# Token layer: values stationary in the probability products, four heads in four column groups, and a new order of gathers and place marks

## What was changed

In the products of probabilities and values, the values of one head (128 x 32: 16 values, a one, 15 zeros) become stationary and the turned probabilities (102 columns) move. Four heads stand in four groups of 32 columns of the array and write four groups of partitions. The products are now issued in two halves of four heads each, the second at the end of the turn. Their result is turned the other way round, so ScalarE copies it (`copy_oT`), and TensorE turns it back by two transposes (`turn_sums`) in the next turn, ahead of the division by the sums. All four rectifications of the feed-forward go to ScalarE (two of four were VectorE's). On GpSimd six gathers (four before) stand ahead of the second norm's inverse roots, and the shift of x follows behind that point in another order. On VectorE, place marks for heads 4 to 7 are made in one block ahead of `normalize_2`, and those for heads 0 to 3 of the next sequence at the end of the turn; before, they were spread over the turn in pairs.

```diff
-        v1 = two("v1", [P, LT, H0, HD0 + 1])
+        v1 = two("v1", [P, LT, H0, 2 * HD0])
-        probsT = sb("probsT", [P, 2, LT, TOP])
+        probsT = sb("probsT", [P, H0, LT, TOP])
+        oT = sb("oT", [P, 2, TOP])
...
                     if following is not None:
                         take_columns(following)
-                        gather(following, range(4))
+                        gather(following, range(6))
+                    if b is not None:
+                        shift_x(b)
                     if f is not None:
                         inverse_root(2 * f + 1)
                         gain_shift_2(f)
-                    if following is not None:
-                        gather(following, range(4, 6))
-                    if b is not None:
-                        shift_x(b)
                     if following is not None:
                         gather(following, range(6, H0))
...
-                def sum_values(i, m):
-                    u, h = i % 2, HEADS[m]
-                    if m == 0:
+                def sum_values(i, half):
+                    u = i % 2
+                    if half == 0:
                         pe.wait_ge(v_ready, i + 1)
                         if i >= 2:
                             pe.wait_ge(h1T_ready, i - 1)
-                    pe.wait_ge(probsT_ready, H0 * i + m + 1)
+                    pe.wait_ge(probsT_ready, H0 * i + HALF_HEADS * (half + 1))
                     for t in range(LT):
-                        ins = nc.tensor.matmul(sums_bank[u][0:TOP, h * (HD0 + 1):(h + 1) * (HD0 + 1)],
-                                               probsT[:, m % 2, t, :], v1[u][:, t, h, :],
-                                               start=(t == 0), stop=(t == LT - 1))
+                        for j in range(HALF_HEADS):
+                            ins = nc.tensor.matmul(
+                                sums_bank[u][2 * HD0 * j:2 * HD0 * (j + 1), TOP * half:TOP * (half + 1)],
+                                v1[u][:, t, 2 * j + half, :], probsT[:, HALF_HEADS * half + j, t, :],
+                                start=(t == 0), stop=(t == LT - 1), skip_group_check=True)
+                            if t == LT - 1:
+                                ins.then_inc(oT_done, 1)
+
+                def turn_sums(i):
+                    pe.wait_ge(oT_ready, i + 1)
+                    for half in range(2):
+                        lo = 2 * TOP + P * half
+                        ins = nc.tensor.transpose(sums_bank[i % 2][0:TOP, lo:lo + P], oT[:, half, :],
+                                                  keep.ident[:, :])
                     ins.then_inc(o_done, 1)
...
@@ TensorE's turn
                     if b is not None:
                         score(b, 0)
+                    if o is not None:
+                        turn_sums(o)
                     if f is not None:
                         down(f)
-                    if b is not None:
-                        turn_probs(b, 0)
                     if n is not None:
                         project_keys(n)
                     if b is not None:
-                        sum_values(b, 0)
-                        turn_probs(b, 1)
+                        turn_probs(b, 0)
                     if o is not None:
                         place_outputs(o)
                     if b is not None:
-                        sum_values(b, 1)
+                        turn_probs(b, 1)
                         score(b, 1)
                         turn_probs(b, 2)
...
                     if o is not None:
                         project_out(o)
                     if b is not None:
-                        sum_values(b, 3)
+                        sum_values(b, 0)
                         turn_probs(b, 4)
...
                     if b is not None:
-                        sum_values(b, 5)
                         turn_probs(b, 6)
+                    if n is not None:
+                        turn_queries(n, b, f)
+                    if b is not None:
+                        turn_probs(b, 7)
                     if o is not None:
                         turn_h1(o)
-                    if n is not None:
-                        turn_queries(n, b, f)
-                    if b is not None:
-                        sum_values(b, 6)
-                    if o is not None:
-                        up(o, (0, 1))
-                    if b is not None:
-                        turn_probs(b, 7)
-                    if o is not None:
-                        up(o, (2, 3))
                     if f is not None:
                         turn_pooled(f)
-                    if b is not None:
-                        sum_values(b, 7)
+                    if o is not None:
+                        up(o)
+                    if b is not None:
+                        sum_values(b, 1)
...
+                def copy_oT(i):
+                    act.wait_ge(oT_done, H0 * (i + 1))
+                    nc.scalar.copy(oT[:, :, :].rearrange("p g r -> p (g r)"),
+                                   sums_bank[i % 2][:, 0:2 * TOP]).then_inc(oT_ready, 1)
...
@@ VectorE's turn
-                    if o is not None:
-                        divide(o)
                     if b is not None:
                         for m in range(HALF_HEADS):
                             least_score(b, m)
                     if o is not None:
+                        divide(o)
                         split(o)
                     if f is not None:
                         add_h1(f)
                         statistics(f, 2 * f + 1)
                     if b is not None:
-                        mark_place(b, 0)
-                        mark_place(b, 1)
+                        for h in range(HALF_HEADS, H0):
+                            mark_place(b, h)
                     if f is not None:
                         normalize_2(f)
                     if o is not None:
                         add_mean(o)
                     if b is not None:
-                        mark_place(b, 2)
-                        mark_place(b, 3)
                         for m in range(HALF_HEADS, H0):
                             least_score(b, m)
-                        mark_place(b, 4)
-                        mark_place(b, 5)
                     if o is not None:
                         add_x(o)
                         statistics(o, 2 * o)
                     if n is not None:
                         shift_v(n)
-                    if b is not None:
-                        mark_place(b, 6)
                     if o is not None:
                         normalize_1(o)
-                    if b is not None:
-                        mark_place(b, 7)
                     if f is not None:
                         pool_pairs(f)
                     if n is not None:
                         spread_queries(n)
-                    if o is not None:
-                        rectify(o, 1)
-                        rectify(o, 3)
+                        for h in range(HALF_HEADS):
+                            mark_place(n, h)
```

More of the change, by code:

```diff
@@ L328, in token_layer @@
         scores_done = [sem(f"scores_done{j}") for j in range(4)]
-        low_ready, probs_ready, probs_turned, probsT_ready, o_done = map(
-            sem, ("low_ready", "probs_ready", "probs_turned", "probsT_ready", "o_done"))
+        low_ready, probs_ready, probs_turned, probsT_ready, oT_done, oT_ready, o_done = map(
+            sem, ("low_ready", "probs_ready", "probs_turned", "probsT_ready", "oT_done", "oT_ready", "o_done"))
         inverse_ready, o_scaled, o_centred, part0_ready, rest_ready, part1_ready, parts_ready = map(
@@ L339, in token_layer @@
         h1_ready, h1_turned, h1T_ready, h1_shifted = map(sem, ("h1_ready", "h1_turned", "h1T_ready", "h1_shifted"))
-        ff_done, ff_act, ff_dve, y_done, z2_ready = map(sem, ("ff_done", "ff_act", "ff_dve", "y_done", "z2_ready"))
+        ff_done, ff_ready, y_done, z2_ready = map(sem, ("ff_done", "ff_ready", "y_done", "z2_ready"))
         fused_ready, fused_turned, fusedT_ready = map(sem, ("fused_ready", "fused_turned", "fusedT_ready"))
@@ L356, in token_layer @@
         ALL_WEIGHTS = 16 * len(loads)
-        CONSTS = 9
+        CONSTS = 11
         HEADS = (0, 2, 4, 6, 1, 3, 5, 7)
@@ L391, in _ @@
                     nc.gpsimd.memset(v1[u][:, :, :, HD0:HD0 + 1], 1.0).then_inc(const, 1)
+                    nc.gpsimd.memset(v1[u][:, :, :, HD0 + 1:], 0.0).then_inc(const, 1)
                 nc.gpsimd.memset(fusedT[:, 0:L + 2:L + 1], 0.0).then_inc(const, 1)
@@ L395, in _ @@
                 nc.gpsimd.memset(head_mask[:, :], -(float(HD0) ** -0.5)).then_inc(const, 1)
-                pool.wait_ge(const, 7)
+                pool.wait_ge(const, 9)
                 nc.gpsimd.affine_select(out=head_mask[:, :], in_=head_mask[:, :], compare_op=ALU.is_ge,
@@ L400, in _ @@
                                         channel_multiplier=1).then_inc(const, 1)
-                pool.wait_ge(const, 8)
```

(66 more changed lines are left out.)

## What the kernel has to compute

```python
k_top = max(1, int(L * TOP_FRAC))                  # 102 of 512
q_norm = jnp.sum(q * q, axis=-1)
_, top_idx = jax.lax.top_k(q_norm, k_top)          # 102 queries for each head
q = q * mask[..., None]
scores = jnp.einsum('bhld,bhmd->bhlm', q, k) * scale
probs = jax.nn.softmax(scores, axis=-1)
attn = jnp.einsum('bhlm,bhmd->bhld', probs, v)
attn_out = attn @ o_w + o_b
h1 = _layernorm(x + attn_out, ln1_g, ln1_b)
ff = jax.nn.relu(h1 @ f1_w + f1_b) @ f2_w + f2_b
h2 = _layernorm(h1 + ff, ln2_g, ln2_b)
fused = h2 + attn_out
y = conv1d(fused, conv_w) + conv_b                 # width 3, then relu, then max of pairs
```

## The kernel as it stood

| | before |
|---|---|
| median of 3 runs | 4283.13 us (4281.62 to 4301.12) |
| profiled execution | 4269.29 us, span 4267.6 us |
| mean granted TensorE clock, of full speed | 0.845 |
| TensorE busy (products) | 3202.6 us, 75% of the span |
| TensorE busy (weight loads) | 2545.3 us, 60% |
| VectorE busy | 2624.5 us, 61% |
| GpSimd busy | 2138.0 us, 50% |
| ScalarE busy | 1592.7 us, 37% |

### Its profile

How to read it: one execution, slowest core, us unless ns; L and a number is a source line. 1 busy time by engine, 2 the same in 40 slices (tenths; PEclk the granted TensorE clock), 3 DMA queues, 4 the chain that set the end, 5 groups by cost and what they waited for, 6 DMA issues and landing times. The chain is left out here.

```text
span 4267.6 us, 70521 instructions
## 1 busy us (share of the span) xinstructions
PE 3202.6 (75%) x23804; PEld 2545.3 (60%) x23804; DVE 2624.5 (61%) x7588; ACT 1592.7 (37%) x3152; POOL 2138.0 (50%) x2266
## 2 busy tenths in 40 slices
PE   5399999999969999999531467357777775999960
PEld 5277777777736666666421345256666664988850
DVE  5566767767647777777457941256677775355542
ACT  3144444444426666666210222122222221544430
POOL 0356665666444444444210047412576667676666
PEclk6599999999979999999655567679888886999985
DMA  5100000100054000000040034500011014766662
GB/s 159 35 20 18 18 23 18 23 18 18 10 220 187 1 1 1 1 1 1 18 111 0 0 65 92 112 17 1 22 35 34 30 33 131 222 212 204 202 185 58
DMA packets 230375, 273.12 MB, mean 64 GB/s; under 512 B 44138, under 2 KB 155626, under 8 KB 229994
## 3 DMA queue, kind: packets, MB, share of 16 engines
q1 hardware_dynamic: 184618, 206.62, 15.2%
q0 software_dynamic: 45440, 62.34, 6.6%
HBM read 129.17 MB, written 139.49 MB: 63 GB/s over the span
## 5 line engine op out<-in xcount | busy, mean ns | idle before, releaser
L2723 POOL DMA_INDIRECT pair_rows<-f_n,f_slots x384 | 379.7, 989 | 160.2 <-issue 108.8
L2735 POOL DMA_INDIRECT f_gath<-done_rows,f_slots x384 | 362.4, 944 | 173.0 <-issue 115.8
L418 POOL DMA_INDIRECT t_q_top<-q_rows,t_top_col x256 | 290.0, 1133 | 98.0 <-issue 68.3
L1174 POOL TENSOR_TENSOR w_qk<-w_t 128x512 f32<-128x512 f32 x128 | 162.7, 1271 | 310.4 <-DVE w_t L1511 310.4
L1406 ACT ACTIVATE w_probs<-w_masked,w_bias,w_root 128x128 f32<-128x128 f32 (+1 forms) x512 | 252.6, 543 | 73.7 <-DVE w_bias L1537 73.7
L1289 PEld LDWEIGHTS w_bank<-w_v,w_probsT 128*128 128x128 f32 x1536 | 197.6, 193 | 100.3 <-ACT w_probsT L1415 85.5
L572 PEld LDWEIGHTS t_sums<-t_v,t_probsT 128*102 128x102 f32 x2048 | 220.2, 177 | 42.6 <-issue 36.1
L733 ACT COPY t_probsT<-t_turned 128x408 f32<-128x408 f32 x256 | 126.9, 496 | 308.8 <-PE t_turned L559 308.8
L2813 PE MATMUL f_bank<-d_mid,d_inv 128*128 128x128 f32 x768 | 179.2, 332 | 70.0 <-ACT d_mid L3052 70.0
L1533 DVE CUSTOM_DVE_ANT_0 w_masked<-w_bank,w_win_mask 128x128 f32<-128x128 f32 (+1 forms) x512 | 162.3, 354 | 111.0 <-PE w_bank L1270 107.1
L572 PE MATMUL t_sums<-t_v,t_probsT 128*102 128x17 f32 x2048 | 220.9, 241 | 4.6 <-ACT t_probsT L733 4.0
(11 more groups left out here) (437 smaller groups left out, 9038.0 us busy)
## 6 DMA issues: line engine op xcount, KB each, us to landing
pair_rows<-w_zeros SPq DMA_DIRECT2D x80, 512.0 KB, 6.6
f_xg<-pair_rows SPq DMA_DIRECT2D x160, 256.0 KB
done_rows<-f_yg SPq DMA_DIRECT2D x160, 256.0 KB
q_xT<-in_xT SPq DMA_DIRECT2D x32, 256.0 KB, 2.8
q_rows<-q_q SPq DMA_DIRECT2D x32, 256.0 KB, 2.7
t_xT<-in_xT SPq DMA_DIRECT2D x32, 256.0 KB, 2.7
t_x<-in_x SPq DMA_DIRECT2D x32, 256.0 KB, 2.8
sum<-r_zeros SPq DMA_DIRECT2D x16, 512.0 KB, 5.9
```

The costliest lines, as they stand in the source:

```text
L418: pool.indirect_dma_start(out=q_top[u][0:TOP, h * HD0:(h + 1) * HD0], out_offset=None, in_=dram["q_rows"], in_offset=bass.IndirectOffsetOn ...
L1174: nc.gpsimd.tensor_tensor(qk[u][:, t, w, :], t1[u][:, r % 2, :, :].rearrange("p h c -> p (h c)"), t2[u][:, r % 2, :, :].rearrange("p h c - ...
L2723: pool.indirect_dma_start(out=keep.pair_rows[c], out_offset=bass.IndirectOffsetOnAxis(ap=slots[:, t * TOP_K + k:t * TOP_K + k + 1], axis=0 ...
L2735: pool.indirect_dma_start(out=gath[t % GATHERED][:, k, :], out_offset=None, in_=keep.done_rows[c], in_offset=bass.IndirectOffsetOnAxis(ap= ...
```

## Timing with the edit

Run time went down by 2.4%.

The change makes the kernel faster: 4186.7 us median (4185.84 to 4191.15, 4 runs) against 4286.23 us before (4281.62 to 4301.12, 4 runs), a ratio of 0.9764 with a 95% interval of 0.9738 to 0.979.

The account below looks back on a forecast made before the run. The prediction took TensorE to set the token layer's time. Its terms, -6.6 + 2.5 + 0.35 + 1.0 + 0.5 - 0.4 = -2.6 us a turn, over 32 turns -83 us, gave 4200 us, range 4150 to 4250.

Parts of the forecast that it names:

- In the token layer TensorE sets the time: Token layer: TensorE bounds a turn of 30.7 us, and only two of its waits show, 1.38 and 0.58 us.
- The value products: TensorE's products of probabilities and values: from 6.6 to about 2.5 us a turn, if column groups overlap as row groups do.
- The two transposes: Added on TensorE in each turn: two transposes, about 0.35 us.
- The new waits for ScalarE: TensorE waits for ScalarE's copies ahead of the eighth turning of probabilities and the feed-forward, about 0.5 us each.
- The wait for h1 grows by some 0.5 us: Ahead of the turning of h1: its chain through VectorE and GpSimd shrinks less than TensorE's list, some 0.5 us more.
- The wait ahead of the value projection: Two marks of 2.06 us ahead of VectorE's addition of x move away; most of 1.38 us goes, 0.4 counted.
- the sum: Token layer: -6.6 + 2.5 + 0.35 + 1.0 + 0.5 - 0.4 = -2.6 us a turn, over 32 turns -83 us.
- The strongest way to the other side: Value products: column groups don't overlap, pass 97 ns plus load 35 ns, 8.5 us a turn, near 4340 us; slower 0.07.

## Afterwards

### Why the prediction was right, and which steps of it failed

The prediction was 4200 us, 4150 to 4250, and the kernel took 4186.7 us. The main cause of the outcome is a pair, and neither half of it makes the time by itself. Before, two things held a turn of 30.75 us: TensorE's list, 28.7 us of busy time at full clock and 30.3 us in a turn with a stretch at the lower clock, and a chain through VectorE, GpSimd and ScalarE of about 30.8 us. The change shortens both. With the new order of marks and gathers alone the kernel ran at 0.9977 of the time before, with everything but that order (the new products and the lists around them) at 0.9928, and with both at 0.9764: together they bring 2.4%, where the two separate gains add up to 0.95%. A part of this is the clock: with the new order alone two turns at full clock took 29.26 us, 1.5 us less than before, but slow stretches fell into nearly all of the others, and why is open.

- "In the token layer TensorE sets the time": half right, and the step that failed most. With the new products in the old order TensorE was busy for 41.7 of 50 us, and a turn still took 30.85 us. The two waits in the trace of before, 1.38 us ahead of the value projection and 0.58 us ahead of the turning of h1, were not small leftovers: at full clock, with TensorE busy for 28.7 us of 30.75, the chain set the turn, and only with a slow stretch was TensorE's list about as long.
- The value products, "6.6 us to 2.5 us a turn": direction and mechanism right. From step to step in TensorE's list they took 5.7 us of a turn before and take 1.8 us now, a saving of 3.9 us where 4.1 us was forecast. An instruction goes through in 28.7 ns where 40 ns was estimated. That the order over the column groups makes this rate is shown: with the same products ordered head by head, so that neighbours stand in one group, an instruction went through in 64 ns, and the kernel took 4276.13 us, the time before.
- The two transposes, "0.35 us": about 0.27 us in the list. Their wait for ScalarE's copy is hidden behind the scores.
- The new waits for ScalarE ahead of the eighth turning of probabilities and the feed-forward, "about 0.5 us each": they measured 0.65 and 0.46 us.
- "The wait for h1 grows by some 0.5 us": wrong, it vanished from its place. The forecast let the chain shrink less than TensorE's list. With six gathers ahead of the second norm's roots instead of four, GpSimd is free when the first norm's statistics end; with GpSimd's old order put back alone it was 3.2 us late, and the kernel took 4303.44 us, 0.4% slower than before the change. The room is small: in the change GpSimd ended h1 at 619.27 us, and TensorE took it up at 619.36, behind two new waits of 0.52 and 0.65 us that now stand ahead of it.
- The wait ahead of the value projection, "most of the 1.38 us goes", of which 0.4 us was counted: all of it went, as the marks moved out of the way of the addition of x. With the marks put back alone 0.46 us of this wait came back, with 1.40 us ahead of the first half of the value products, and the kernel took 4247.51 us.
- Missing from the sum: three waits of TensorE, 0.64 us ahead of the placing products, 0.47 us ahead of the turning of the attention and 0.52 us ahead of the turning of the queries. A collision plays into the first two: GpSimd's shift of x (629.41 to 630.69) now runs beside VectorE's subtraction, which takes 1.56 us instead of 0.29. With the shift moved back alone the subtraction took 0.29 us again, the second of the waits was gone, and the first stayed at 0.52 us behind a copy of ScalarE's; the kernel took 4177.06 us, not clearly less than the change.
- The strongest way to the other side, no overlap of column groups and 4340 us: with the products ordered head by head this case was run, at 4276.13 us. Its size was too large, since a pass and its load took 64 ns together and not 97 + 35. Its sum was off as well: 8.5 - 6.6 us is 1.9 us a turn, 61 us, which gives the 4340; with the transposes and waits of the forecast it is 3.35 us a turn, 107 us, and near 4390 us.

The sum came out near the truth, -2.6 us a turn against 30.75 - 28.4 = -2.35 us at full clock, and that is partly luck, because the misses cancel. TensorE's busy time in such a turn fell from 28.7 to 25.6 us, 3.1 us, where the forecast's terms give 3.75 us: the products saved 0.2 us less, and some 0.5 us were lost in other steps of the new list. TensorE's waits grew from 2.0 to 2.8 us, where the terms give 1.1 us more: two old waits went where one was to grow, and three unforeseen ones came. The clock was no term of the sum, though eight turns of before took 32.0 to 33.9 us around slow stretches. The medians moved 16 us further than the profiled spans, since the profiled execution of before was one of its shorter ones.

### What to carry to other kernels

When the busiest engine still shows a wait or two in each turn of a pipeline, a second chain may be as long as its list: here a cut in either alone was worth 0.2% and 0.7%, and both together 2.4%. So read the turn twice, as the list of the busiest engine and as the chain through the others, and price the change by the shorter cut. A fixed list makes small fillers expensive: two marks, 2.3 us together in that place, or two gathers, ahead of the step that another engine waits for, held the whole turn.

### What the runs showed of the hardware

- TensorE's granted clock did not rise with its busy time. With the new order alone TensorE was busy for 998.75 of the layer's 1030.7 us, more than before (971.18 of 1025.4), had 26 slow stretches between 250 and 1100 us where before had 16, and the layer's granted clock fell from 0.93 to 0.90. But the busy time alone does not decide: with the new products alone it was busy for 872.24 of 1010.7 us at 0.94, and with GpSimd's old order put back alone for 910.13 of 1058.4 us at 0.89. In the change, the 15 slow stretches between 250 and 1100 us all began 0.1 to 1.0 us behind the last of the 96 placing products, small bf16 products with 16 columns moving; with GpSimd's old order put back, 26 of 35 began 14 to 16 us behind it, around waits such as one of 2.91 us ahead of the turning of the queries. The Trainium skill, page "TensorE: Matmul & The Clock Gate", section "What's actually happening", states two levels, 1.2 and 2.4 GHz, and that activity releases the lower one. The two levels agree with the rows; activity as the profile's busy time shows it does not tell them apart here. Why the slow stretches came more often was not isolated.
- Instructions of float32 over 102 columns with 32 stationary columns go through at one in 28.7 ns, the weight load included, when consecutive products stand in four different column groups, and at one in 64 ns when they stand in the same one.
- VectorE's subtraction with both inputs in SBUF, beside a GpSimd addition with both of its inputs there, lasted until that addition ended: 629.29 to 630.85 us beside 629.41 to 630.69. The Trainium skill, page "SBUF — State Buffer", section "SBUF: two separate sides", describes a port pair that the two engines share, which one of them holds for a whole instruction; the 1.56 us against 0.29 us when the addition was elsewhere agree with it. By the rows the subtraction began 0.12 us ahead of the addition and still ended last.
